# Expert stages: gathers spread between the adding transfers, the first of three sums added in the expert loop

## The diff under test

Gathers: instead of one before every expert's transfer, 14 are issued first and then about four between five adding transfers, by a list. Sums: transfers n = 0 to 14 go round the three sums, n = 15 to 27 alternate between sums 2 and 1, so sum 0 is complete with n = 12. Its load is cut into eight pieces of two tiles, started in the expert loop, and VectorE adds them during experts 24 to 31. After the loop sums 1 and 2 are left.

```diff
--- before.py
+++ after.py
@@ -28,13 +28,16 @@
 EG = P // SLOT_HI
 NG = E // EG
 HALF = NT // 2
-ROWS_IN, ROWS_OUT, AHEAD = 12, 8, 10
+ROWS_IN, ROWS_OUT = 12, 8
 FETCH = 4
 RESIDENT = 20
 COMBINED = (0, 1, 2, 4)
 SCATTERED = [e for e in range(E) if e not in COMBINED]
 SUMS = 3
-SUM_OF = [n % SUMS for n in range(len(SCATTERED))]
+EARLY_END = 15
+SUM_OF = [n % SUMS if n < EARLY_END else 1 + n % 2 for n in range(len(SCATTERED))]
+EARLY_ADD = [24 + q for q in range(NT // 2)]
+GATHERED_AT = [min(E, ROWS_IN + 2 + (4 * n + 2) // 5) for n in range(len(SCATTERED))]
 PAIR = 2 * P
 SUM_AT = [10 + m for m in range(NT)]
 ON_ACT = tuple(range(2, NT, 4))
@@ -232,7 +235,8 @@
         fetched = [sem(f"fetched{i}") for i in range(E // FETCH)]
         rt_banked, rt_copied, gu_banked, silu_done, act_ready, y_banked, y_done = map(
             sem, ("rt_banked", "rt_copied", "gu_banked", "silu_done", "act_ready", "y_banked", "y_done"))
-        acc_loaded = [[sem(f"acc{a}_loaded{q}") for q in range(4)] for a in range(SUMS)]
+        early_loaded = [sem(f"early_loaded{q}") for q in range(NT // 2)]
+        acc_loaded = [None] + [[sem(f"acc{a}_loaded{q}") for q in range(4)] for a in range(1, SUMS)]
         x_added = [sem(f"x_added{a}") for a in range(SUMS)]
         iota_made, lo_done, marked, sum_banked, sum_added = map(
             sem, ("iota_made", "lo_done", "marked", "sum_banked", "sum_added"))
@@ -289,7 +293,12 @@
                 fetch(i)
 
             sp.wait_ge(factor_ready, 1)
-            for a in range(SUMS):
+            sp.wait_ge(scattered[0], 16 * SUM_OF.count(0))
+            for q in range(NT // 2):
+                ts = slice(2 * q, 2 * q + 2)
+                sp.wait_ge(gu_banked, EARLY_ADD[q] - 2)
+                sp.dma_start(acc[:, 0, ts, :], token_acc[0][:, ts, :]).then_inc(early_loaded[q], 16)
+            for a in range(1, SUMS):
                 sp.wait_ge(scattered[a], 16 * SUM_OF.count(a))
                 for q in range(4):
                     ts = slice(q * NT // 4, (q + 1) * NT // 4)
@@ -329,14 +338,13 @@
             pool.wait_ge(spare_zeroed, 16)
             pool.wait_ge(xn_stored, 64)
             pool.wait_ge(score_stored, 32)
-            for e in range(AHEAD):
+            for e in range(GATHERED_AT[0]):
                 gather(e)
             pool.wait_ge(acc_zeroed, 16 * SUMS)
-            for e in range(E):
-                if e + AHEAD < E:
-                    gather(e + AHEAD)
-                if e in SCATTERED:
-                    scatter(SCATTERED.index(e))
+            for n in range(len(SCATTERED)):
+                if n and GATHERED_AT[n] > GATHERED_AT[n - 1]:
+                    gather(GATHERED_AT[n] - 1)
+                scatter(n)
 
         @block.scalar
         def _(act):
@@ -712,11 +720,20 @@
                 dve.scalar_tensor_tensor(x[:, m, :], slot_bank[m % 2][:, 0:M], factor[:, m:m + 1], x[:, m, :],
                                          ALU.mult, ALU.add).then_inc(sum_added, 1)
 
+            def add_early(q):
+                dve.wait_ge(early_loaded[q], 16)
+                for t in range(2 * q, 2 * q + 2):
+                    ins = dve.scalar_tensor_tensor(x[:, t, :], acc[:, 0, t, :], factor[:, t:t + 1], x[:, t, :],
+                                                   ALU.mult, ALU.add)
+                ins.then_inc(x_added[0], 1)
+
             copy_rows(0)
             for e in range(E):
                 if e + 1 < E:
                     copy_rows(e + 1)
                 gated(e)
+                if e in EARLY_ADD:
+                    add_early(EARLY_ADD.index(e))
                 if e - 1 in COMBINED:
                     lower(e - 1)
                 if e == FACTOR_AT:
@@ -738,8 +755,8 @@
                     if e == PLACE_AT[g]:
                         index(g)
 
-            dve.wait_ge(factor_ready, 1)
-            for a in range(SUMS):
+            dve.wait_ge(x_added[0], NT // 2)
+            for a in range(1, SUMS):
                 for q in range(4):
                     dve.wait_ge(acc_loaded[a][q], 16)
                     for t in range(q * NT // 4, (q + 1) * NT // 4):
```

## The computation

```python
_, topk_idx = jax.lax.top_k(scores + bias[None, :], K)      # 8 of 64; 32 are real experts
...
buf = jnp.zeros((E, CAP, H), xf.dtype).at[ids_s, pos].set(x_exp[order], mode='drop')   # 128 slots per expert
gu = jnp.einsum('ech,ehf->ecf', buf, w_gate_up)
g, u = jnp.split(gu, 2, axis=-1)
act = jax.nn.silu(g) * u
y = jnp.einsum('eci,eih->ech', act, w_down)
...
routed_out = jnp.einsum('tk,tkh->th', w_r, y_exp)
out = routed_out * (1.0 + w_z.sum(-1, keepdims=True))
...
x = x + 0.5 * _L0_ffn_ref(_layernorm(x), ...)
x = x + _L0_attn_ref(_layernorm(x), ...)
x = x + 0.5 * _L0_ffn_ref(_layernorm(x), ...)
```

## Baseline

| | |
|---|---|
| median of 3 runs | 1668.99 us (1666.9 to 1669.96) |
| profiled execution, its own time | 1669.19 us |
| span of that execution | 1667.1 us |
| TensorE (PE) busy | 1528.7 us (92%) |
| VectorE (DVE) busy | 1267.7 us (76%) |
| ScalarE (ACT) busy | 984.5 us (59%) |
| GpSimd (POOL) busy | 384.3 us (23%) |
| adding transfers (L323) on GpSimd | 56, 91.4 us busy |
| gathers (L314) on GpSimd | 64, 64.0 us busy |

### One profiled run, no edit

One profiled execution on the slowest core, in us unless ns is written; L12 is line 12 of the kernel. 1 busy time (PEld: TensorE's weight loads), 2 busy tenths in 40 slices (PEclk: granted clock), 3 DMA queues, 4 the chain that ended last, 5 costly groups with the idle time before them and its releaser, 6 DMA issues. The chain is left out here.

```text
span 1667.1 us, 29190 instructions
## 1 busy us (share of the span) xinstructions
PE 1528.7 (92%) x9302; PEld 1281.8 (77%) x9302; DVE 1267.7 (76%) x2853; ACT 984.5 (59%) x2444; POOL 384.3 (23%) x323
## 2 busy tenths in 40 slices
PE   7793799999998999999989999999999999998890
PEld 4692578888887888888878888888788888875690
DVE  6664887878777878788778788787888787867554
ACT  2121676666766676766766766666767677652230
POOL 1684502020205020202140202011301012000782
PEclk9797899999999999999999999999999999999895
DMA  9787200000000000000000000000000000009788
GB/s 309 203 226 172 89 7 1 6 0 6 0 14 3 7 1 6 0 6 7 7 2 7 1 6 3 3 7 7 1 7 4 3 3 0 1 3 297 207 198 226
DMA packets 85474, 85.87 MB, mean 52 GB/s; under 512 B 8448, under 2 KB 82304, under 8 KB 85376
## 3 DMA queue, kind: packets, MB, share of 16 engines
q1 hardware_dynamic: 74240, 67.87, 12.9%
q0 software_dynamic: 11136, 16.78, 5.3%
HBM read 56.82 MB, written 27.82 MB: 51 GB/s over the span
## 5 line engine op out<-in xcount | busy, mean ns | idle before, releaser
L1249 PE MATMUL at_o<-at_pt,at_vv 128*128 128x512 f32 (+3 forms) x1920 | 496.1, 380 | 5.9 <-DVE at_pt L1397 5.4
L1222 PE MATMUL at_s<-at_kt,at_qt 128*128 128x512 f32 (+3 forms) x1920 | 480.8, 376 | 12.9 <-ACT at_prob L1124 7.7
L1131 ACT ACTIVATE at_pt<-at_t 128x512 fp32r<-128x512 f32 (+3 forms) x640 | 339.0, 537 | 234.3 <-PE at_t L1238 231.7
L1124 ACT ACTIVATE at_prob<-at_s,at_neg_max 128x512 f32<-128x512 f32 (+3 forms) x640 | 396.9, 627 | 114.2 <-DVE at_neg_max L1379 96.1
L1397 DVE TENSOR_TENSOR at_pt<-at_t,at_pt 128x512 fp32r<-128x512 f32 (+3 forms) x640 | 381.8, 606 | 106.6 <-ACT at_pt L1131 104.0
L1374 DVE TENSOR_REDUCE at_row_max<-at_s 128x1 f32<-128x512 f32 (+2 forms) x576 | 345.3, 618 | 80.7 <-PE at_s L1222 77.0
L1222 PEld LDWEIGHTS at_s<-at_kt,at_qt 128*128 128x128 f32 x1920 | 322.1, 190 | 55.6 <-ACT at_prob L1124 12.2
L1249 PEld LDWEIGHTS at_o<-at_pt,at_vv 128*128 128x128 f32 x1920 | 314.8, 190 | 53.0 <-DVE at_pt L1397 12.9
L1238 PE MATMUL at_t<-ident,at_prob 128*128 128x128 f32 x2176 | 330.2, 274 | 1.3 <-DVE at_vv L1364 1.3
L1067 POOL TENSOR_TENSOR at_swapped<-at_swapped,at_sin 128x512 f32<-128x512 f32 x80 | 107.0, 1337 | 946.9 <-ACT at_swapped L1101 946.6
L1238 PEld LDWEIGHTS at_t<-ident,at_prob 128*128 128x128 f32 x2176 | 262.8, 141 | 53.8 <-issue 2.2
(11 more groups left out here) (198 smaller groups left out, 1391.7 us busy)
## 6 DMA issues: line engine op xcount, KB each, us to landing
ffn_wgu<-in_L_ffn_w_gate_up_dram SPq DMA_DIRECT2D x16, 1024.0 KB, 6.8
ffn_acc_dram<-zeros SPq DMA_DIRECT2D x6, 2176.0 KB, 17.4
ffn_acc<-ffn_acc_dram SPq DMA_DIRECT2D x24, 512.0 KB, 8.7
ffn_wd<-in_L_ffn_w_down_dram SPq DMA_DIRECT2D x16, 512.0 KB, 8.8
ffn_row_dram<-ffn_xn SPq DMA_DIRECT2D x8, 512.0 KB, 7.8
x<-in_L_attn_x_dram SPq DMA_DIRECT2D x4, 512.0 KB, 5.7
at_wq_raw<-in_L_attn_w_aq_dram SPq DMA_DIRECT2D x16, 128.0 KB, 2.1
at_wo_raw<-in_L_attn_w_ao_dram SPq DMA_DIRECT2D x16, 128.0 KB, 2.0
```

The source lines that it names most:

```text
L1124: nc.scalar.activation(prob[(a // NB) % 2][:, a % NB, k0:k1], score_bank(a, ch)[:, 0:k1 - k0], ACT.Exp, bias=neg_max[:, a % STATS:a % STAT ...
L1131: nc.scalar.activation(pt[:, item_no(i, j) % SLOTS, 0, c0:], t_bank[bank_of(kind, (what, which))][:, c0:], ACT.Copy).then_inc(t_hi, 1)
L1222: ins = pe.matmul(out, qt[:, qi, a * P:(a + 1) * P], kt[:, ki, k0:k1], start=m == 0, stop=m == 2 and ch < i)
L1249: ins = pe.matmul(o_bank[:, c0:], vv[:, vi, j, :], pt[:, slot, pi, c0:], start=m == 0 and j == 0, stop=m == 2 and j == NB * (i + 1) - 1)
```

## A guess before measuring

The prediction took GpSimd to set the end of the expert stages; 8.3 - 1.1 - 2.0 = 5.2 us per stage, 10.5 us in all, from 1668.99 to about 1658.5 us, range 1652.5 to 1664.5 us.

## Measured

Run time stayed within half a per cent, up by 0.26%.

| | before | after |
|---|---|---|
| median of 17 runs | 1669.21 us (1666.9 to 1671.81) | 1673.87 us (1669.02 to 1677.68) |
| span of the profiled execution | 1667.1 us | 1672.1 us |
| GpSimd idle before adding transfers, both stages | 19.3 us | 39.6 us |
| first to last transfer started, first / second stage | 75.65 / 76.00 us | 84.33 / 86.24 us |
| last transfer started to the stage's end, first / second | 27.50 / 30.30 us | 20.27 / 23.03 us |

The kernel became slower: the ratio is 1.0026, with a 95% interval of 1.002 to 1.0033. The last two lines of the table are differences of starts in the two timelines (the first stage's end is the first matmul of attention, at 173.31 and 175.69 us). Behind the last transfer 7.2 and 7.3 us are gained; the transfers before it take 8.7 and 10.2 us longer.

A forecast was written before the change was run, and what follows sets the result against it.

The forecast's parts named there:

- What GpSimd does sets the end: Expert stages: GpSimd, not TensorE, sets the end; it is full from first to last transfer, so spreading gathers doesn't shorten it.
- Eight adding steps in the loop, where VectorE has room: Expert loop: eight small adding steps move in, where VectorE has room and TensorE runs ahead of the transfers.
- 8.3 us per stage gained behind the last transfer: Stage tail: 16 adds fewer, 6.4 us, and remaining adds starting 1.85 us sooner; about 8.3 us gained per stage.
- The earlier end of one sum: Stage tail: sum 1's last transfer is now the one before the last, 1.85 us earlier, so adds start sooner.
- 2 us for the pair on one sum: Transfers 14 and 15, both to sum 2: the second waits for the first's landing, put at 2 us per stage.
- "Nearly nothing" for two sums in turn: After transfers 14 and 15: pair spacing of 3.70 us equals a landing of 3.66 us, so nearly nothing is lost.
- 1.1 us idle near the front: Seventh transfer: free about 2.6 us earlier, but its expert's product and eviction aren't ready; about 1.1 us idled per stage.
- The strongest way to slower: Early loads stretch landings to 8.3 us for 13 transfers: 19 us more per stage, about 1691 us; slower 0.06.
- the forecast gain of 10.5 us: Both expert stages together: 5.2 us gained per stage, 10.5 us in all, from 1668.99 to about 1658.5 us.

## Review

### Why the prediction was wrong

**The cause.** The transfers of an expert stage now wait for one another. Their stretch grows by 8.7 and 10.2 us in the two stages, and that is more than the 7.2 and 7.3 us gained behind the last of them, so 1669.21 us became 1673.87. The largest part, 4.5 and 5.0 us, is one wait: transfers 14 and 15 go to the same sum, and 14, started 2.1 and 3.4 us behind the last weight fetch of 1.5 MB, lands only after 7.0 and 7.5 us. Two edits show it independently. With the roles of two sums exchanged, so that 14 and 15 no longer meet, the kernel took 1667.32 us (ratio 0.9989, 6.2 us below the change). With the pair kept but the weight fetch issued four experts sooner, 14 landed after 4.4 and 5.2 us and the kernel took 1667.13 us (ratio 0.9992, 5.7 us below).

- **What GpSimd does sets the end: right.** Its number of instructions is unchanged, and the gathers alone, spread with the three sums left as they were, made the kernel slower (1675.41 us, ratio 1.0035). The added idle time on GpSimd, 8.5 and 10.3 us in the two stages, accounts for the longer stretches.
- **Eight adding steps in the loop, where VectorE has room: right.** While they run, in the second stage from 1618 to 1643 us, GpSimd waits no longer than 0.4 us before any of transfers 16 to 23.
- **8.3 us per stage gained behind the last transfer: nearly right, 7.2 us measured.** The 16 adds taken out of the tail were worth 6.46 us as the rows said (19.34 us for 48 adds, 12.88 for 32). The earlier end of one sum was put at 1.85 us and gave 0.8, because its first load took 4.79 instead of 3.76 us beside the last transfer. With the early sum loaded at the end again the kernel took 1684.78 us, so the loading in the loop itself pays its 12 us.
- **2 us for the pair on one sum: the term that failed.** The prediction named the pair, but sized the wait from a median landing of 4.1 us over the whole span. The landing that counts is that of one transfer at one time. The trace of the kernel before had it, transfer by transfer: 13 and 14 of the second stage landed after 7.7 and 6.2 us, beside the same weight fetch. With 3.2 us between the two issues, a landing of 7.0 to 7.5 us and 0.7 us from landing to start, the wait is 4.5 to 5.0 us.
- **"Nearly nothing" for two sums in turn: wrong by 1.5 to 1.7 us per stage, and by 4 to 6 without late gathers.** The pair spacing of 3.70 us was set against a landing of 3.66 us. The 0.7 us that GpSimd takes from a landing to the start of the transfer that waited for it was left out; waiting pairs came every 4.4 to 4.8 us. With the sums changed alone and the gathers in the old order, eleven transfers stood behind the last gather and lost 4.2 and 6.1 us, of which some 2 us in the second stage because one of them landed after 5.9 us and not because of the 0.7 us; with the gathers spread, six stood there and lost 1.7 and 1.5 us. The spread gathers are of use only there.
- **1.1 us idle near the front: 2.3 and 2.4 us measured.** By the prediction's own rows it is 1.5 us: the product and its eviction end at 1581.7 us and GpSimd would be free at 1580.2 (second stage of the kernel before). At transfer 6, which the prediction named, it was 1.2 and 1.0 us. Transfer 2, one gather earlier than before, already waited 0.9 us for its expert, and transfer 5 waited 0.3 and 0.6 us for transfer 2, which landed after 8.3 and 8.6 us.
- **The strongest way to slower was named as a rate, and came as single waits.** The prediction let the early loads stretch every landing to the maximum. Taking the early loads away left the landing of transfer 14 at 6.5 us and the wait at 4.0 us. The weight fetch was the cause, and its effect is local. The early loads did lengthen landings, those of transfers 15 and 19 from 3.7 or 3.8 to 4.8 to 5.3 us, but nothing in the changed kernel waited for these.

The sum by the measured terms: in the first stage 7.2 - 2.3 - 4.5 - 1.7 = -1.3 us, in the second 7.3 - 2.4 - 1.4 - 5.0 - 1.5 = -3.0 us; 4.3 us slower, where 4.66 us were measured (1.4 us is transfer 13's wait in the second stage, which the prediction did not name). Of the 14.8 us between this and the forecast gain of 10.5 us the pair makes 5.5, the two sums in turn 3.2, the front 2.5, the smaller gain in the tail 2.1 and transfer 13 1.4. The pair is the largest miss, but the others together are larger: with the pair alone sized right the sum would have given about 1664 us. Even without the pair's wait the forecast gain of 10.5 us is not there: with the roles exchanged it was 0.11%, since transfer 16 then waits 1.2 and 2.1 us for 14 and the front and the tail still lose.

How the weight fetch stretches the landing is shown only in part. Between 1590 and 1616 us the queue of the fetches and loads took 53.8% of the 16 DMA engines' time and that of the transfers and gathers 41.0%, so the engines were all but full. By the Trainium skill, DMA: Bandwidth & Descriptors, section Queues, rings and completion order, each DMA engine goes round its queues packet by packet. The trace agrees so far as the landing of an adding transfer doubles, from 3.7 us in the quiet tail to 7.0 and 7.5 us beside the fetch; it does not show the packets' order. That the engines are full is not enough: while transfer 14 of the second stage was under way (1608.44 to 1615.94 us) the profile gives the two queues 70.5 and 32.5%, and with the fetch issued four experts sooner (1604.33 to 1609.53 us) 42.1 and 61.7%. Both pairs add up to some 103%, as the profile counts packets: the engines are as full, yet the landing takes 5.2 us in place of 7.5.

Open: no kernel had both the roles exchanged and the fetch moved, nor gathers ahead at the front and spread at the end, so whether the parts add up to a clear gain isn't known. The share of the early loads in the landing of transfer 14, 0.5 to 1.0 us, rests on one trace each. What in the fetch lengthens a landing is open.

### What to carry to other kernels

When a chain of transfers waits on itself, size each link from the landing of that transfer at that time, plus the time from landing to the next start (0.7 us here), and not from the median of the span: the median was 4.1 us, the link that counted 7.0 and 7.5 us. When the number of buffers or sums in turn is cut, look first at the change-over, where two neighbours can fall on the same one, and at what bulk transfer is issued there; moving either was worth 6 us here. On an engine that is full from first to last, reordering alone gained nothing here (1675.41 us with the gathers alone spread): early slots given free are lost if the work for them isn't ready, and late slots are worth something only if they fill a wait.

### What the runs showed of the hardware

- GpSimd starts an indirect transfer 0.30 us after its previous instruction when nothing holds it, but 0.7 us after the landing of the transfer it waited for (0.02 us and then "0.69 issue" twice in the chain of waits, behind the landings at 1641.69 and 1646.46 us).
- An adding transfer of 128 rows of 1 KB lands after 3.6 to 4.0 us near the end of a stage (transfers 21 to 27, before and after the change) and, in the changed kernel, after 5.4 to 9.3 us if it starts up to 4 us behind a weight fetch of 1.5 MB; the 9.3 us were those of transfer 13 of the second stage after the change, started 0.2 us behind the fetch.
- The changed kernel's time is spread over 8.7 us in 17 runs, that of the kernel before over 4.9 us. That the time follows the landings, now that waits on single landings stand in the chain, would explain it, but no run tests it.
